# Split maxima of the attention layers: from eight partitions to rows of the stacked queries by transfers on the chip

## The edit

The DRAM scratch for the split maxima, its semaphore and SyncE's wait between the two transfers are gone. `turn_max` on SyncE issues three transfers, one for each part: eight partitions of `npart`, 256 bf16 each, go into one row of `qs`. Heads 0 and 8 wait for all three, and ScalarE, before it overwrites `npart`, waits for the rows of the sequence before to have landed.

```diff
-        nscratch = nc.dram_tensor(f"{kind}_nscratch", (2, 2, 3, CH, S), BF16).ap()
...
-        n_out = sem("n_out")
...
                 def turn_max(self, b, par, c):          # SyncE
 
                     settle(n_ready, 2 * b + c + 1)
-                    sp.dma_start(nscratch[par, c].rearrange("a h t -> h a t"), npart[:, c, :, :]).then_inc(n_out, 16)
-                    settle(n_out, 16 * (2 * b + c + 1))
-                    sp.dma_start(qs[ROWS:ROWS + 3, par, c * CH:(c + 1) * CH, :], nscratch[par, c]).then_inc(n_in[c], 16)
+                    for k in range(3):
+                        row = ROWS + k
+                        sp.dma_start(qs[row:row + 1, par, c * CH:(c + 1) * CH, :], npart[:, c, k, :]).then_inc(n_in[c], 16)
...
                 def head(self, b, par, h):              # TensorE
                     if h % CH == 0:
-                        pe.wait_ge(n_in[h // CH], 16 * (b + 1))
+                        pe.wait_ge(n_in[h // CH], 3 * 16 * (b + 1))
...
                 def turn_max(self, b, par, c):          # ScalarE
                     act.wait_ge(nt_done, 2 * b + c + 1)
                     wait(act, n_ready, 2 * b + c - 1)
-                    wait(act, n_out, 16 * (2 * b + c - 1))
+                    wait(act, n_in[c], 3 * 16 * b)
```

## The program it belongs to

```python
x = x + attn0(layernorm(x))            # causal, with rope           -> stage causal
x = x + xattn0(layernorm(x), ctx)      # 120 context tokens          -> stage cross
x = x + ffn0(layernorm(x))             # product-key experts         -> stage peer
x = x + attn1(layernorm(x))            # a band of the scores biased -> stage band
x = x + xattn1(layernorm(x), ctx)      # bidirectional attention flow -> stage bidaf
x = x + ffn1(layernorm(x))             # 8 experts, top 2            -> stage moe

# each attention: b sequence, h head, q query, k key
scores = einsum('bhqd,bhkd->bhqk', Q, K) / sqrt(d)
probs = softmax(scores, axis=-1)       # exp(scores - max over k) / sum over k
heads = einsum('bhqk,bhkd->bhqd', probs, V)
```

## Where the time went without the edit

| What | us |
|---|---|
| median of 3 runs | 3727.76 |
| profiled execution, its own time | 3728.29 |
| its span in the trace | 3726.5 |
| TensorE busy in the span | 3259.4 (87%) |
| TensorE waiting at line 608 for the maxima rows: causal / cross / band | 0.3 / 38.3 / 2.4 |
| SyncE waiting between the two transfers (line 491): causal / cross / band | 51.9 / 58.1 / 59.0 |
| TensorE busy per 100 us, at 300 (causal) / 700 (cross) / 2700 (band) | 93.29 / 81.28 / 88.75 |
| granted TensorE clock there, as a share of full | 1.00 / 0.95 / 1.00 |

### Profiler output for the unedited kernel

The page is one execution under the profiler, slowest core; times in us unless marked ns, Lnnn a source line. Parts: engine busy times, 40 slices in busy tenths (PEclk is TensorE's granted clock), DMA queues, the critical chain, the costliest instruction groups (busy, mean ns, idle before and its releaser), DMA issues. The chain is left out here.

```text
span 3726.5 us, 93465 instructions
## 1 busy us (share of the span) xinstructions
PE 3259.4 (87%) x33694; PEld 2767.7 (74%) x33695; DVE 2724.6 (73%) x10791; ACT 1198.5 (32%) x3136; POOL 2145.3 (58%) x2454
## 2 busy tenths in 40 slices
PE   6999968776499999999999999878888799799998
PEld 4777745554488888888888888865555587799998
DVE  6666634454999999999999999948888577433333
ACT  1434435543222222222222222215565322122221
POOL 4444435551577777777777777767887233233333
PEclk8999979997799999999999999989999799899999
DMA  5444424443000000000000000015554131566665
GB/s 153 110 122 125 106 70 118 123 114 125 1 2 2 2 2 2 2 2 2 2 2 2 2 2 2 2 37 134 133 129 118 55 117 53 144 181 182 183 184 131
DMA packets 255729, 277.62 MB, mean 74 GB/s; under 512 B 43870, under 2 KB 200286, under 8 KB 254814
## 3 DMA queue, kind: packets, MB, share of 16 engines
q1 hardware_dynamic: 241694, 253.40, 23.5%
q0 software_dynamic: 13632, 18.91, 3.5%
HBM read 187.34 MB, written 72.29 MB: 70 GB/s over the span
## 5 line engine op out<-in xcount | busy, mean ns | idle before, releaser
L1262 POOL TENSOR_TENSOR peer_hot_v<-peer_hot_e,peer_parts 80x512 bf16<-80x512 bf16 x768 | 991.0, 1316 | 323.8 <-DVE peer_hot_e L1305 314.4
L1081 PE MATMUL peer_ps_u<-peer_up,peer_g 128*128 128x256 f32 x2048 | 533.7, 407 | 0.6 <-DVE x_all L1403 0.6
L1062 PEld LDWEIGHTS peer_ps_h<-peer_xnT,peer_down 128*128 128x128 f32 x4096 | 509.3, 196 | 15.6 <-DMA peer_down<-in_peer_down 1.0
L1062 PE MATMUL peer_ps_h<-peer_xnT,peer_down 128*128 128x128 f32 x4096 | 509.1, 279 | 0.7 <-DMA peer_down<-in_peer_down 0.7
L1072 PE MATMUL peer_ps_w<-peer_hot_v,peer_hot_u 80*128 80x32 bf16 x12288 | 347.5, 177 | 151.6 <-DVE peer_g L1317 103.2
L1072 PEld LDWEIGHTS peer_ps_w<-peer_hot_v,peer_hot_u 80*128 80x128 bf16 x12288 | 337.2, 97 | 173.4 <-issue 92.8
L1081 PEld LDWEIGHTS peer_ps_u<-peer_up,peer_g 128*128 128x128 f32 x2048 | 393.1, 202 | 53.3 <-issue 1.0
L1159 ACT ACTIVATE peer_g<-peer_ps_h 128x512 f32<-128x512 f32 x256 | 152.8, 597 | 842.5 <-PE peer_ps_h L1062 842.1
L1309 DVE TENSOR_TENSOR peer_hot_u<-peer_count,peer_uvT 80x2048 bf16<-80x2048 bf16 x256 | 348.7, 1362 | 0.0
L2237 POOL DMA_INDIRECT out<-moe_y,moe_target x71 | 112.5, 1585 | 312.5 <-DVE moe_y L2336 309.7
L2181 PE MATMUL moe_ps_t<-moe_xgT,moe_w 128*128 128x128 f32 x2272 | 266.7, 276 | 0.0
(11 more groups left out here) (370 smaller groups left out, 7084.2 us busy)
## 6 DMA issues: line engine op xcount, KB each, us to landing
moe_w<-in_moe_w SPq DMA_DIRECT2D x142, 512.0 KB, 4.5
causal_qs<-causal_qscratch SPq DMA_DIRECT2D x32, 384.0 KB, 3.9
cross_qs<-cross_qscratch SPq DMA_DIRECT2D x32, 384.0 KB, 3.6
band_qs<-band_qscratch SPq DMA_DIRECT2D x32, 384.0 KB, 3.9
route_w<-in_moe_w SPq DMA_DIRECT2D x8, 1024.0 KB, 5.9
causal_qscratch<-causal_part SPq DMA_DIRECT2D x32, 192.0 KB, 2.7
causal_kscratch<-causal_part SPq DMA_DIRECT2D x32, 192.0 KB, 2.0
causal_ks<-causal_kscratch SPq DMA_DIRECT2D x32, 192.0 KB, 4.2
```

Of the source, the lines that this page charges most:

```text
L1062: mm = nc.tensor.matmul(ps_h[:, n % 2, k * P:(k + 1) * P], down[:, c, 4 * n + k, :], xnT[:, par, c, :], start=(c == 0), stop=(c == DC - 1))
L1081: mm = nc.tensor.matmul(ps_u[:], g[:, par, v, :], up[:, v, :], start=(v == 0), stop=(v == EV - 1))
L1262: ins = nc.gpsimd.tensor_tensor(hot_v[0:SEL, n % RING, part], hot_e[0:SEL, n % RING], w, ALU.mult)
```

## Forecast, written ahead of the run

The prediction took the relay as last to arrive at cross's head 0, where TensorE waits. 16 sequences x (1.2 + 0.5) = 27 us, plus about 1 us per stage start, made 30 us: 3698 us, range 3678 to 3717.

## On the chip

New time over old: 0.9967, so close to no change.

The changed kernel takes 3716.15 us (median of 7 runs, 3712.56 to 3719.03) beside 3727.76 us of the kernel before, measured again with it (7 runs, 3726.78 to 3730.75). The ratio is 0.9967, 95% interval 0.9957 to 0.9977: about 12 us faster, where 30 us were forecast.

What follows compares the result with a forecast made beforehand.

Steps and rivals of the forecast that it cites:

- where the relay counts: Cross, head 0: the relay arrives last, TensorE waits 17 times, 38.3 us together; in causal and band it hardly waits.
- three issues at about 0.3 us each: SyncE's row transfers in cross: the last issued at about 717.15, after a first issue at 716.52.
- 1.2 us that were to be won in each sequence: Cross, head 0: it may start at about 719.1 instead of 720.31, leaving about 0.6 us of each wait.
- The leg before: Cross, one sequence: from SyncE's store issue at 716.52 to head 0 at 720.31, 3.79 us in all.
- matmul of 0.42 us: Cross: after the 1.83 us gap the same matmul takes 0.42 us, later 0.27; after 0.91 us still 0.28.
- 1 us at the start of each stage: Start of each attention stage: head 0 waits on the same relay there, so about 1 us is gained each.
- the clock: Cross: with 0.6 us of wait left it mostly stays up; up to 1 us per sequence, half counted.
- nothing for SyncE's other transfers: SyncE no longer stands 1.9 us between legs; stacking and gathering transfers leave earlier, given nothing as TensorE doesn't wait for them.
- The rival: Cross, head 0: three transfers take 6 us instead of 3.79, about 3762 us; slower by over 0.2% had chance 0.05.
- The 19 us forecast for the rows in cross: Cross, head 0: 1.2 us off the wait for the rows in each of 16 sequences.

## Review

### Why the direction was right and the size wrong

**Main cause of the measured outcome.** The kernel became about 12 us faster, not 30, because the way through DRAM was mostly a wait of SyncE, and the way on the chip is issue time of SyncE, nearly as long. Three transfers from SBUF to SBUF took 0.69 us each to issue, 2.09 us in line, where the store, its landing and the second issue took 2.39 us. From the first issue to head 0 it is 3.41 us after and 3.77 us before, means of the 15 sequences of cross that wait there. That is 0.36 us saved per sequence, 15 x 0.36 = 5.4 us; TensorE's wait for the rows fell by 6.4 us (38.3 to 31.9 us), the wait for the exponentials behind it rose by 2.7 us (11.6 to 14.3 us), and the stage became 5.8 us shorter (383.1 to 377.3 us). Band gave 6.7 us and causal took 3.2 us, both told below. With every row sent in two transfers of half the size, so that the issues doubled with the same bytes and pieces, the kernel took 67 us longer than with the change.

**Right: where the relay counts.** In cross the rows were the last to arrive at head 0, and with the change made in cross alone the kernel took 0.9972 of the time before (0.9963 to 0.9981).

**Wrong: "three issues at about 0.3 us each".** This is the step that failed: what the three row transfers cost SyncE. The price was taken from the store to DRAM (0.28 us), but a transfer with both ends on the chip is dearer to issue: the same eight partitions cost 0.29 us into a run of 4 KB in DRAM and 0.69 us into a row of SBUF. The last of the three issues was to begin 0.63 us after the first; it begins 1.47 us after it, and the 0.84 us between them are most of the 1.2 us that were to be won in each sequence. The profile before had a row of the right kind: the four gathering transfers, which bring the heads' outputs from `oq` to `oqp`, SBUF to SBUF, took 2.51 us, 0.63 each. With that, the last of three issues begins 1.25 us after the first and lands 2.0 us later, 3.25 us in all, close to the 3.27 us that most sequences took; in part by luck, as the last issue begins later than that and head 0 follows it by 1.79 us, not 2.0.

**Right: the leg before.** The prediction took 3.79 us from one sequence; the mean of 15 is 3.77 us, though they lie between 3.04 and 5.04 us. Its reading of the matmul of 0.42 us was loose: that matmul stands 2.2 us behind a gap of 1.82 us in the sequence before, and the 0.28 us set beside it is another matmul, of line 584.

**Not seen: 1 us at the start of each stage.** The first wait for the rows fell from 2.31 to 1.84 us in cross and from 0.19 us to none in band; in causal there was none at the start.

**Wrong, as a consequence: the clock.** About 8 us were counted for a clock that stays up once the gap at head 0 is 0.6 us. The gap stayed at 1.2 to 1.9 us in most sequences, and the granted clock of 552 to 850 us rose from 0.91 only to 0.93 (the 298 us begin in different sequences, so this is rough).

**Wrong: nothing for SyncE's other transfers.** SyncE was to be free 1.9 us earlier, and that was counted as nothing, as TensorE was said not to wait for the stacking and gathering transfers. SyncE is 0.3 us earlier, and TensorE does depend on what it issues next: before the change, 10.5 of the 11.6 us of waits for the exponentials in cross stood right behind a copy of ScalarE that had waited, and the kernel makes this copy wait for the gathering transfers. In the other stages band gained some 6 us, which the forecast had at 1 us, and causal lost some 2 us (with the change in these two alone the kernel took 0.9991 of the time before, 0.9982 to 1.0); so a good part of the gain came by luck, from a term put at nothing. In band the rows of one sequence were late before, where the stores ahead of them took long to issue; SyncE and TensorE before:

```profile
2645.83 2.52 SPq L467 DMA_DIRECT2D band_qscratch<-band_part  x3
2648.45 0.29 SPq L489 DMA_DIRECT2D band_nscratch<-band_npart  x1
2650.39 0.25 SPq L491 DMA_DIRECT2D band_qs<-band_nscratch  x1
```

```profile
2652.13 0.39 PE L608 MATMUL band_ps<-band_qs,band_ks 99*128 99x256 bf16 x2 [2.21 <-DMA band_qs<-band_nscratch]
2652.36 0.38 PE L598 MATMUL band_ps_n<-ident,band_nmax 128*8 128x128 f32 x2
2652.58 0.55 PE L584 MATMUL band_ps<-band_ks,band_qs 96*128 96x256 bf16 x2
2652.92 0.63 PE L608 MATMUL band_ps<-band_qs,band_ks 99*128 99x256 bf16 x2
```

After the wait the matmuls ran at the lower level of the clock, 1.2 of 2.4 GHz, for some 3 us (0.63 instead of 0.38 us; granted clock 0.50 from 2653 to 2656 us), and from head 0 to head 0 the two sequences around it took 26.9 and 25.3 us where their neighbours take 24.6: 3.0 of the 6.7 us. After the change no head of band waits for rows. With the DRAM way left in band, one head again waited 1.9 us. Another 2.0 us lie in the last full sequence, 24.5 us before and 22.5 after. There the gathering transfers stand behind the relay, the exponentials behind them, and TensorE's wait for these became shorter; before and after:

```profile
2886.94 0.39 PE L608 MATMUL band_ps<-band_qs,band_ks 99*128 99x256 bf16 x2 [1.90 <-ACT band_probT L707]
```

```profile
2878.95 0.39 PE L606 MATMUL band_ps<-band_qs,band_ks 99*128 99x256 bf16 x2 [0.65 <-ACT band_probT L705]
```

With the DRAM way left in band this wait was 1.81 us, and 0.75 us with the change in causal and band alone. In causal, near its end, the gathering transfers took longer to issue behind the rows, and ScalarE waited longer for them; before and after:

```profile
469.67 2.85 SPq L500 DMA_DIRECT2D causal_oqp<-causal_oq  x4
473.96 0.38 ACT L723 ACTIVATE causal_oq<-causal_ps_o 128x256 f32<-128x256 f32 x1 [3.77 <-DMA causal_oqp<-causal_oq]
```

```profile
470.18 3.28 SPq L498 DMA_DIRECT2D causal_oqp<-causal_oq  x4
474.89 0.38 ACT L721 ACTIVATE causal_oq<-causal_ps_o 128x256 f32<-128x256 f32 x1 [4.19 <-DMA causal_oqp<-causal_oq]
```

TensorE's gap behind it grew from 1.72 to 2.13 us, and the granted clock of the ten microseconds around it was 0.83 instead of 1.00. That causal loses was seen in both kernels with three rows in line (502.4 and 502.5 us beside 499.3 to 500.9). The longer wait is not what they share: with the change in cross alone, and so the DRAM way in causal, ScalarE waited 4.16 us and TensorE 2.10 us at the same place with the clock at 1.00 behind it, and with the change in causal and band alone 3.84 and 1.78 us. What they share is the clock: from that gap to the next wait TensorE took 12.0 us in both, at 0.86, and 10.7 us at 1.00 with the DRAM way in causal, before and with cross alone changed. That is 1.4 us of the loss; why the clock fell only there is open.

**The rival did not come.** It was that transfers of eight pieces into one partition land one after another, 6 us for the three. Head 0 started 1.79 us after the last of three issues began in most sequences, and with six transfers for the same rows 1.64 us after the last of six.

**More was not to be had from this wait alone.** With the relay moved forward on SyncE and the rows sent as they got ready, the wait for the rows fell by another 18 us and that for the exponentials rose by 15 us, since the gathering transfers stand in the same line. The 19 us forecast for the rows in cross, 16 x 1.2 us, would probably have met this second wait even at 0.3 us an issue; how much of them would have been left was not measured.

### What to carry to other kernels

Price an issue by rows of the same kind of transfer, with the same memories at its two ends and a like shape, and not by its bytes or pieces alone: the same pieces took 0.29 us to issue into DRAM and 0.69 us into SBUF, and into DRAM itself a store from 8 partitions took 0.28 us and the stores of the queries from 128 took 0.49 us in the median. One transfer replaced by several can cost the issuing engine as much as the round trip that it removes. Before counting a shorter wait, see what else the engine that issues has in its line, and which wait stands right behind the one removed.

### What was not expected of the hardware

- On SyncE an issue from SBUF to SBUF took 0.57 us for four pieces of 512 bytes and 0.69 us for eight; from SBUF to DRAM 0.28 us for 24 pieces and 0.29 us for eight; from DRAM to three rows of SBUF 0.24 us.
- The change added 960 packets, 10 for each of its 96 relays. The Trainium skill, page "DMA: Bandwidth & Descriptors", section "Why a DMA increments its semaphore by 16 and not by 1", states that a transfer issued from SyncE runs on the largest number of engines up to 16 that divides the slowest dimension with more than one element of both sides, and that each of them posts a completion. The trace agrees, if pieces and completions are counted: before 24 + 8 for the store and 3 + 3 for the read, after 3 x (8 + 8), which is 48 - 38 = 10 more; and the packets under 512 bytes rose by 1248, which is 96 x 13, the completions alone (24 beside 11).
